# Where GpSimd makes the half-precision pairs of the third attention's weights

### What does this kernel compute?

```python
def _mha(x, y, wq, wk, wv, ...):
    xn = _ln(x, lnx_g, lnx_b)
    yn = _ln(y, lny_g, lny_b)
    q = jnp.einsum('bsc,hcd->bhsd', xn, wq)
    k = jnp.einsum('btc,hcd->bhtd', yn, wk)
    v = jnp.einsum('btc,hcd->bhtd', yn, wv)
    a = jax.nn.softmax(jnp.einsum('bhsd,bhtd->bhst', q, k) * D ** (-0.5), axis=-1)
    ...
    x_out = x + o @ li1_w + li1_b
    h = jax.nn.gelu(_ln(x_out, ln3_g, ln3_b) @ li2_w + li2_b, approximate=False)
    return x_out + h @ li3_w + li3_b
x = _ln(xx, ln1_g, ln1_b)
x = x + _mha(x, x, a1_wq, a1_wk, a1_wv, ..., causal=True)
x = _ln(x, ln2_g, ln2_b)
return x + _mha(x, ee, a2_wq, a2_wk, a2_wv, ..., causal=False)
```

### Which lines change?

The three pairs of halves (wq, wk, wv) were made in the first step, ahead of the deviations of the second step. Now one pair is made in each of the third, fourth and fifth step, behind that step's `gpsimd_rstd`.

```diff
@@ mha_ffn, gpsimd_program @@
             if 0 <= n + 2 < NB:
                 ln.gpsimd_rstd(n + 2)
             if n == 0:
                 nc.gpsimd.wait_ge(before.av_done, before.values)
             if n == 0 and routing:
                 routing.gpsimd_prepare()
-            if n == 0 and after:
-                for i in range(3):
-                    after.gpsimd_split(i)
+            if after and 2 <= n < 5:
+                after.gpsimd_split(n - 2)
             for slot in range(SLOTS):
```

### Where does the old version spend its time?

How to read it: one execution, slowest core, us unless ns; L and a number is a source line. 1 busy time by engine, 2 the same in 40 slices (tenths; PEclk the granted TensorE clock), 3 DMA queues, 4 the chain that set the end, 5 groups by cost and what they waited for, 6 DMA issues and landing times.

```text
span 1431.5 us, 42872 instructions
## 1 busy us (share of the span) xinstructions
PE 1334.5 (93%) x17912; PEld 871.1 (61%) x17912; DVE 988.8 (69%) x2236; ACT 844.7 (59%) x1325; POOL 653.8 (46%) x1118
## 2 busy tenths in 40 slices
PE   6899999998999999989999999898989999999995
PEld 3455555554455554456667666665766777777685
DVE  6688887875555555678988988764578887875232
ACT  3677777775666665567677776653466666531231
POOL 4455555533001003255666665443347775455254
PEclk8899999998999999999999999999999999998998
DMA  7000000000500000000000000111011111122441
GB/s 224 3 3 3 3 3 3 3 3 2 147 24 0 1 1 1 1 2 18 32 32 18 33 32 18 33 42 49 1 32 46 47 47 47 48 90 84 147 147 33
DMA packets 55186, 53.78 MB, mean 38 GB/s; under 512 B 9305, under 2 KB 49245, under 8 KB 54738
## 3 DMA queue, kind: packets, MB, share of 16 engines
q1 hardware_dynamic: 51154, 44.24, 10.2%
q0 software_dynamic: 2816, 6.11, 1.2%
q10 hardware_dynamic: 1024, 0.69, 0.2%
HBM read 20.34 MB, written 14.49 MB: 24 GB/s over the span
## 4 chain that ended last, share of the span: by engine, by line
PE 72%; DVE 11%; DMA 4%; SPq 3%; ACT 3%; issue 3%; POOL 2%; another core or an unknown queue 0%; ACTq 0%; POOLq 0%; DVEq 0%
PE psum L1552 5%; PE psum L1215 4%; PE psum L941 4%; PE psum L942 4%; PE psum L943 4%; PE psum L1179 3%; PE psum L1580 3%; DVE a_nm L603 3%; PE psum L2589 2%; PE psum L2564 2%; DVE b_nm L1635 2%; SPq L795 2%; PE psum L521 2%; DMA a_QT<-a_nmT 2%; PE psum L2033 2%
## 5 line engine op out<-in xcount | busy, mean ns | idle before, releaser
L1635 DVE TENSOR_REDUCE b_nm<-psum 128x4 f16<-128x1024 f32 x128 | 157.2, 1228 | 44.8 <-PE psum L1557 44.6
L720 ACT ACTIVATE a_prob<-psum 128x768 f32<-128x768 f32 (+1 forms) x160 | 136.2, 853 | 63.5 <-PE psum L458 61.8
L603 DVE TENSOR_REDUCE a_nm<-psum 128x4 f16<-128x1024 f32 (+1 forms) x96 | 117.2, 1223 | 42.1 <-PE psum L488 29.3
L772 POOL TENSOR_SCALAR_AFFINE_SELECT a_prob<-a_prob 128x512 f32<-128x512 f32 x128 | 82.4, 644 | 125.7 <-ACT a_prob L720 125.4
L171 POOL TENSOR_TENSOR f_ln_rstd<-f_ln_tmp,pow_half 128x4 f32<-128x4 f32 x24 | 25.4, 1058 | 202.2 <-DVE f_ln_tmp L160 202.1
L1069 ACT ACTIVATE xo_sb<-psum,f_w_h_s 128x512 f32<-128x512 f32 x64 | 44.1, 689 | 85.5 <-PE psum L943 85.5
L1552 PE MATMUL psum<-b_QTh,b_KTh 32*128 32x256 f16 x512 | 70.6, 272 | 14.9 <-DVE b_nm L1635 12.7
L1557 PE MATMUL psum<-b_KTh,b_QTh 32*128 32x256 f16 x512 | 70.8, 273 | 0.0
L1552 PE MATMUL psum<-b_QTh,b_KTl 32*128 32x256 f16 x512 | 69.7, 267 | 0.0
L1552 PE MATMUL psum<-b_QTl,b_KTh 32*128 32x256 f16 x512 | 69.6, 267 | 0.0
L1557 PE MATMUL psum<-b_KTh,b_QTl 32*128 32x256 f16 x512 | 69.6, 269 | 0.0
(11 more groups left out here) (449 smaller groups left out, 4657.5 us busy)
## 6 DMA issues: line engine op xcount, KB each, us to landing
f_h_wh<-b_rden SPq DMA_DIRECT2D x64, 128.0 KB, 2.2
f_h_wh<-c_rden SPq DMA_DIRECT2D x64, 128.0 KB, 2.1
expert_in<-empty SPq DMA_DIRECT2D x8, 662.5 KB, 11.4
m_xt<-expert_in SPq DMA_DIRECT2D x7, 662.5 KB
m_w<-in_L_ffn_w_dram SPq DMA_DIRECT2D x16, 256.0 KB
x_sb<-in_x_dram SPq DMA_DIRECT2D x8, 256.0 KB, 4.2
f_w_h_w<-in_L_ffn_h_w_dram SPq DMA_DIRECT2D x2, 1024.0 KB, 7.4
out_dram<-m_send SPq DMA_DIRECT2D x8, 256.0 KB, 2.5
```

Source lines behind the costliest of these rows:

```text
L603: nc.vector.tensor_reduce(out, psum[:, banks, :].rearrange("p i (a b) -> p i a b", a=groups), X, ALU.max, negate=True).then_inc(max_done, 1)
L720: nc.scalar.activation(prob[unit % 5][:, :, 0:width], psum[:, first:first + 2, 0:width], ACT.Exp, scale=SCALE).then_inc(exp_done, 1)
L772: nc.gpsimd.affine_select(out=diagonal, in_=diagonal, compare_op=ALU.is_ge, fill=0.0, base=0, pattern=[[0, 4], [1, P]], channel_multiplier ...
L1635: v.tensor_reduce(self.nm[:, :, :].rearrange("p t (j r) -> p j t r", r=32)[:, 2 * e:2 * e + 2, :, g], self.pr.psum[:, 2:4, :].rearrange("p ...
```

### How long did it take before?

| | before |
|---|---|
| time, median of 3 | 1431.26 us |
| the profiled execution's own time | 1433.22 us |
| its span in the profile | 1431.5 us |
| TensorE busy | 1334.5 us (93%) |
| VectorE busy | 988.8 us (69%) |
| ScalarE busy | 844.7 us (59%) |
| GpSimd busy | 653.8 us (46%) |
| mean granted TensorE clock | 0.972 of full speed |
| share of the chain that ended last | PE 72%, DVE 11%, DMA 4%, SP's queue 3%, ACT 3%, issue 3%, POOL 2% |

### Did it help?

New time over old: 0.9956, so close to no change.

| | before | after |
|---|---|---|
| median of 20 runs each | 1434.24 us (1429.12 to 1439.33) | 1427.54 us (1424.00 to 1432.68) |
| ratio | | 0.9956, 95% interval 0.9944 to 0.9967 |
| span of the profiled execution | 1431.5 us | 1427.3 us |
| mean granted TensorE clock | 0.972 | 0.971 |
| share of the chain that ended last | PE 72%, DVE 11%, POOL 2% | PE 75%, DVE 11%, POOL 1% |

The change makes the kernel faster by 0.44%, that is 0.0044 × 1434.24 = 6.3 us, with an interval of 4.7 to 8.0 us (the two medians lie 6.7 us apart). The kernel before itself had a median of 1434.24 us in these 20 runs, 3.0 us above the median of the three runs told ahead of the prediction, which are among the 20.

What follows compares the result with a forecast made beforehand. The prediction took all later work to hang on TensorE, so the step's excess came off the whole time: 1431.26 − 7.05 = 1424.2 us. It predicted 1424.3 us, range 1423.0 to 1427.0.

Steps and rivals of the forecast that it cites:

- one delay: Second feed-forward: GpSimd's 8.89 us weight wait, then three pairs of halves, together hold the fourth group's deviation; VectorE waits 11.62 us.
- The gain in the step: Second feed-forward on TensorE: the step of 14.49 us falls to 7.44 us, a gain of 7.05 us.
- the normalised tokens: Fourth group, second feed-forward: deviation follows its input at about 972, tokens ready near 974.5, ahead of transposes at 980.3.
- Gap and slow clock: TensorE at the fourth group's transposes: a gap of about 4.7 us and a slow clock of about 2.3 us both go.
- The added work: GpSimd, three later steps: one pair of halves costs 1.8 us each, fitting in 6.53 us idle before the next deviation.
- The pair in the fifth step: Delays the third attention's first un-normalised tokens by 1.8 us; nothing on TensorE needs them so soon.
- the last step of the sum: Whole kernel: all later work hangs on TensorE, so the step's 7.05 us come off 1431.26 us, giving 1424.2 us.

### Why the forecast gain was right and the forecast time was not

**The main cause, shown.** The time comes from one delayed group of tokens. Before, GpSimd waited 8.89 us for the last of eleven weight loads and then worked 5.4 us on halves, all ahead of the reciprocal deviation of the fourth group. With the change that deviation starts 0.31 us after the start of the instruction that makes its input; before, it started 10.7 us after it, so it was 10.4 us late. The group can be late by about 5.7 us: with the change its normalisation ends at 979.02 and its transposes start at 984.69. The rest was TensorE's idle time of 4.58 us, with the slow clock behind it, and a step of 14.49 us. With the change the step takes 7.45 us and the kernel 0.44% less (0.9956, 0.9944 to 0.9967).

**That the wait and the work were both needed was not seen ahead.** The prediction told of both as one delay. Of the wait of 8.89 us only the last 5.0 delayed the deviation, since the deviation could not have started before 972.3 and the wait ended at 977.26; the work added 5.4. Each is under 5.7 us, and together they are above it. With the halves left in the first step but waiting for their own three loads alone, the wait was over before the input was made. The deviation was 4.4 us late, the step took 7.44 us and the ratio was 0.9963 (0.9940 to 0.9986). With the wait for all weights left there and the halves moved, the deviation was 5.6 us late, the step took 7.65 us and the ratio was 0.9958 (0.9939 to 0.9978). Either cure takes away the gap.

**The gain in the step held.** Forecast were 7.05 us off the step, the excess over a step without the gap; 7.04 went. Forecast was also that the normalised tokens would be ready at 974.5, 5.8 us ahead of the transposes; they were ready 5.7 us ahead. Over many runs the gain is 6.3 us (4.7 to 8.0); the interval holds the forecast 7.05.

**Gap and slow clock.** Forecast was 4.7 us for the wait and 2.3 us for the matmuls behind it at a slow clock. With 20 matmuls of constants in the gap, the granted clock stayed at 1.00 and the step took 12.40 us, so the clock was worth 2.1 us of the step, in that one trace. The time of the whole kernel did not show it: the ratio was 1.0001 (0.9982 to 1.0020). Before, TensorE was idle from 980.3 to 984.9, and the clock fell to its 1.2 GHz level only in that idle time: the mean was 1.00 from 978 to 982, 0.60 from 982 to 986, 0.55 in the next 4 us and 1.00 again after them.

```profile
978.00:982.00 4.00, 2.34 (x10) 1.03 (x8) 0.00 (x0) 1.38 (x2) 3.84 (x5) 1.00 0.03 7
...
986.00:990.00 4.00, 4.00 (x17) 2.96 (x16) 2.69 (x13) 1.47 (x2) 1.49 (x2) 0.55 0.00 0
990.00:994.00 4.00, 4.00 (x26) 3.04 (x25) 1.56 (x5) 0.69 (x1) 0.00 (x0) 1.00 0.01 2
```

(Columns: window, its length, busy us and instructions of PE, PEld, DVE, ACT, POOL, then granted clock, DMA share, GB/s; kernel before.) The Trainium skill (TensorE: Matmul & The Clock Gate, What's actually happening) says that an idle array falls to 1.2 GHz and a busy one is given 2.4 GHz; the trace agrees, 0.60 with the gap and 1.00 without it or with it filled.

**The added work fits.** Forecast was 1.8 us for a pair, hidden in GpSimd's idle time. The first pair ran from 987.05 to 988.90, and GpSimd still idled 4.62 us ahead of the next deviation. The pair in the fifth step was forecast to delay the third attention's first un-normalised tokens by 1.8 us at no cost. GpSimd made them 5.89 us behind that step's first hidden matmul instead of 4.11, and TensorE's first transposes of that attention's tokens came 17.9 us behind it in both kernels. Spreading over three steps was not needed: with all three pairs in the second step behind its deviation, the ratio was 0.9960 and the steps took 7.44 and 7.45 us.

**What failed is the last step of the sum, "1431.26 − 7.05 = 1424.2 us", with a range up to 1427.0.** It took the median of three runs, 1431.26 us, as the level of the kernel before. Those three lay within 0.7 us of each other, but the median of 20 was 1434.24 us, with single runs from 1429.12 to 1439.33, and 1435.23 us in 35 others. From 1434.24 the same sum gives 1427.2, beside 1427.54 measured. The term was right and the base was 3 us low, and a range 4 us wide had no room for that. The other 17 runs have a median of 1434.58 us, so the three were low by bad luck, as far as the runs show. But a figure that put them in doubt was at hand: the profiled execution's own time of 1433.22 us, 1.9 us above the highest of the three. The traces show how such scatter looks: the two profiled executions stood 4.5 us apart before the first moved instruction, and behind the touched step they drifted by +2.3 and −4.0 us. In the third attention's first 40 us the granted clock was 0.96 before and 0.87 after. It was 1.00 with only the wait left in the first step, 0.91 with the halves there and waiting for their own loads, 0.96 with the gap filled, and 0.87 with all pairs in the second step, so it does not follow the change. What sets it was not tried.

### What carries over to other kernels?

On an engine that runs in program order, look at what a wait for a load stands in front of. A wait and the work behind it may each fit the slack of the next user and still overrun it together, so compare their sum with that slack, and move either one. Read the gain from the step where it acts, add the step's slow clock behind the gap, and set the range by the scatter of the time's base as well as by the size of the change.

### What was unexpected of the hardware?

VectorE's normalisation of four tiles took 1.11 to 1.12 us alone, but 2.30 us where GpSimd made a pair of halves beside it, in the kernel after at 987.19. It is hidden here, since the transposes of that group start at 992.14 and it ends at 989.49. One of its four instructions took most of the added time: it ran 1.32 us, from 987.66 to 988.98, where the shortest of the four took 0.33. GpSimd's subtraction ran from 987.74 to 988.90. The Trainium skill (SBUF — State Buffer, SBUF: two separate sides) says that GpSimd and a VectorE instruction in a two-port mode take turns at a shared pair of ports and do not run side by side. This trace fits that: that one instruction ended just behind the subtraction, and the 1.2 us added in all are of the size of that subtraction (1.16 us). That this normalisation runs in such a mode is not shown.

The last of the third attention's weights landed 11.5 us after the first was issued, and issuing took most of that. In the kernel before, the issue on the queue ran from 965.67 us to 973.03 us for eleven loads, and each landed 2.3 to 4.6 us after its issue, a 256 KB one after 3.2 us and a 64 KB one, the last, after 4.6. Fewer or smaller loads were not tried. Giving the three that were needed first a semaphore of their own cut the wait by 6 us without moving a load. Of these, 5.0 us had delayed the deviation.
